# First attention: chunk sums from row exponentials, logarithms in the turned scores, values stationary, output kept turned

### What does this kernel compute?

```python
# B = 4, S = 1024, HID = 128, NH = 16, NKV = 4, HD = 64, SPLIT = 64, C = S // SPLIT = 16
scores = jnp.einsum('bhqd,bhckd->bhcqk', q, kc) * scale
w = jax.nn.softmax(scores.astype(jnp.float32), axis=-1).astype(q.dtype)
chunk_out = jnp.einsum('bhcqk,bhckd->bhcqd', w, vc)
sum_w = w.sum(axis=-1, keepdims=True)
combined = (chunk_out * sum_w).sum(axis=2)
total = sum_w.sum(axis=2)
out = combined / (total + 1e-09)
out = out.transpose(0, 2, 1, 3).reshape(B, S, NH * HD)
return out @ w_o.T

# the whole: xn = layernorm(x); x = x + attention(conv(xn)) * silu(ffn(xn)); then a second such layer
```

### Which lines change?

The row scores stay in PSUM. The maxima are turned for each tile and put on the row scores by a second product (`less_maxima`), ScalarE takes the exponentials of the rows (`exp_rows`), GpSimd halves them twice and VectorE adds up each chunk (`sum_chunks`). For four tiles at a time VectorE forms the coefficients, with the division by the total in them, ScalarE takes their logarithm, and this is turned and copied to further rows of the second operand of the turned scores, so that the exponential of a unit holds the coefficient already. The values (64 columns) are now the stationary operand and 256 columns of the exponentials the moving one; the two halves of a unit's queries go to the partitions 0 to 63 and 64 to 127 of one bank, where all eight key blocks are added up. The result is turned already and is used as it stands in the output product. The loops over sequences and heads are unrolled. Query weights are kept doubled for all heads, keys and values have two buffers by sequence, and the gate's products stand ahead of the first tile.

The diff, cut to its core; n counts tiles, u counts units, a group is four tiles of a head:

```diff
--- before.py
+++ after.py
...
+        e_turned = flat1[:, 0:RING * BANK].rearrange("p (a q) -> p a q", a=RING)
+        keys = [kst[:], flat1[:, NT * C:NT * C + NKV * S // 2].bitcast(F16).rearrange("p (k s) -> p k s", k=NKV)]
+        keys2 = [kst2[:], flat1[:, NT * C + NKV * S // 2:2 * NT * C].bitcast(F16).rearrange("p (k s) -> p k s", k=NKV)]
+        values = [vbd[:, i * NKV * S // 2:(i + 1) * NKV * S // 2].rearrange("p (k t d) -> p k t d", k=NKV, t=T)
+                  for i in range(2)]
+        att_turned = flat2[:, 0:NH * BANK].rearrange("p (h a q) -> p h a q", h=NH, a=2)
...
+        def tile_of(n):
+            return n // QT, n // T, n % QT // T, n % T
+        def slot_units(s):
+            return [2 * (s - 6), 2 * (s - 6) + 1] if 0 <= s - 6 < QT else []
...
+        def turn_bank(kind, i):
+            return 4 + turn_of[kind, i] % 2
...
-                def head(H, g, j, left):
-                    if left >= 2:
-                        pool.wait_ge(q_psum, START + (H + 1) * W1B)
-                        stage_wq(H + 2, g, j + 2, j % 2)
-                    for t in range(T):
-                        n = H * T + t
-                        w = weighted_sb[t % 2]
-                        pool.wait_ge(weighted, START + n + 1)
-                        nc.gpsimd.tensor_tensor(w[:, 0:8, :], w[:, 0:8, :], w[:, 8:16, :], ALU.add).then_inc(tree_step, 1)
-                        pool.wait_ge(tree_step, n * 3 + 1)
-                        nc.gpsimd.tensor_tensor(w[:, 0:4, :], w[:, 0:4, :], w[:, 4:8, :], ALU.add).then_inc(tree_step, 1)
-                        pool.wait_ge(tree_step, n * 3 + 2)
-                        nc.gpsimd.tensor_tensor(w[:, 0:2, :], w[:, 0:2, :], w[:, 2:4, :], ALU.add).then_inc(tree_step, 1)
-                        pool.wait_ge(tree_step, n * 3 + 3)
-                        nc.gpsimd.tensor_tensor(big2[:, t, bass.ds(g * REP * D + j * D, D)], w[:, 0, :], w[:, 1, :],
-                                                ALU.add).then_inc(chunks_summed, 1)
...
+            for n in range(B * QT):
+                w = e_rows[n % 2]
+                pool.wait_ge(rows_exped, n + 1)
+                nc.gpsimd.tensor_tensor(w[:, :, 0:32], w[:, :, 0:32], w[:, :, 32:64], ALU.add).then_inc(rows_halved, 1)
+                pool.wait_ge(rows_halved, 2 * n + 1)
+                nc.gpsimd.tensor_tensor(w[:, :, 0:16], w[:, :, 0:16], w[:, :, 16:32], ALU.add).then_inc(rows_halved, 1)
...
+            def exp_rows(n):
+                act.wait_ge(s_full, n + 1)
+                if n >= 2:
+                    act.wait_ge(z_ready, n - 1)
+                nc.scalar.activation(e_rows[n % 2][:].rearrange("p c k -> p (c k)"),
+                                     ps[:, 2 * (n % 2):2 * (n % 2) + 2, :].rearrange("p a b -> p (a b)"),
+                                     ACT.Exp).then_inc(rows_exped, 1)
+            def exp_unit(u):
+                act.wait_ge(st_psum, u + 1)
+                if u >= RING:
+                    act.wait_ge(pv_psum, u - RING + 1)
+                nc.scalar.activation(e_turned[:, u % RING, :], ps[:, turn_bank("scores", u), :], ACT.Exp).then_inc(e_ready, 1)
+            def log_coefs(group):
+                act.wait_ge(coef_ready, group + 1)
+                if group >= 1:
+                    act.wait_ge(lz_split, group)
+                nc.scalar.activation(lz[:].rearrange("p t c -> p (t c)"), coef[:].rearrange("p t c -> p (t c)"),
+                                     ACT.Ln).then_inc(lz_ready, 1)
+            def keep_outputs(group):
+                act.wait_ge(pv_psum, (group + 1) * T)
+                nc.scalar.copy(att_turned[:, group % NG // 2, group % 2, :], ps[:, 6, 0:2 * P]).then_inc(att_ready, 1)
...
+                for s in range(LAST_SLOT):
+                    units = slot_units(s)
+                    if slot_queries(s - 1):
+                        h, i = slot_queries(s - 1)
+                        qi = (b * NH + h) * 2 + i
+                        leading(qi, turn_bank("queries", qi))
+                    if s % HALF == 1 and 0 <= s - 5 < QT:
+                        log_coefs(b * NG + (s - 5) // HALF)
+                    if s % HALF == 3 and 0 <= s - 11 < QT:
+                        keep_outputs(b * NG + (s - 11) // HALF)
+                    if units:
+                        exp_unit(b * 2 * QT + units[0])
+                    if s < QT:
+                        exp_rows(b * QT + s)
+                    if units:
+                        exp_unit(b * 2 * QT + units[1])
...
+            def maxima(n):
+                dve.wait_ge(s_psum, n + 1)
+                if n >= 2:
+                    dve.wait_ge(mt_psum, n - 1)
+                nc.vector.tensor_reduce(negm[:, n % 2, :],
+                                        ps[:, 2 * (n % 2):2 * (n % 2) + 2, :].rearrange("p a (c k) -> p (a c) k", k=D),
+                                        AX, ALU.max, negate=True).then_inc(s_max, 1)
+            def fold_maxima(n):
+                _, H, _, t = tile_of(n)
+                dve.wait_ge(mt_psum, n + 1)
+                nc.vector.tensor_scalar(q2[H % 3][MAXROWS, t * P:(t + 1) * P], ps[0:NCH, 7, 0:P], 0.25, None,
+                                        ALU.mult).then_inc(m_folded, 1)
+            def sum_chunks(n):
+                dve.wait_ge(rows_halved, 2 * n + 2)
+                nc.vector.tensor_reduce(zsum[:, n % HALF, :], e_rows[n % 2][:, :, 0:16], AX, ALU.add).then_inc(z_ready, 1)
+            def coefs(group):
+                dve.wait_ge(z_ready, (group + 1) * HALF)
+                do(nc.vector.reciprocal(zinv[:], zsum[:]))
+                do(nc.vector.tensor_tensor(sumw[:], zsum[:], zinv[:], ALU.mult))
+                do(nc.vector.tensor_reduce(total[:], sumw[:], AX, ALU.add))
+                do(nc.vector.tensor_scalar(total[:], total[:], 1e-9, None, ALU.add))
+                do(nc.vector.reciprocal(tinv[:], total[:]))
+                do(nc.vector.tensor_tensor(sumw[:], sumw[:], zinv[:], ALU.mult))
+                if group >= 1:
+                    dve.wait_ge(lz_ready, group)
+                nc.vector.tensor_tensor(coef[:], sumw[:], wide(tinv[:], NCH), ALU.mult).then_inc(coef_ready, 1)
+            def split_logs(group):
+                dve.wait_ge(lz_ready, group + 1)
+                if group >= 1:
+                    dve.wait_ge(lz_psum, group)
+                do(nc.vector.tensor_copy(mhl[:, :, 0:16], lz[:]))
+                nc.vector.tensor_tensor(mhl[:, :, 16:32], lz[:], mhl[:, :, 0:16], ALU.subtract).then_inc(lz_split, 1)
+            def fold_logs(group):
+                dve.wait_ge(lz_psum, group + 1)
+                half = group % 2
+                nc.vector.tensor_copy(q2[group // 2 % 3][ZROWS, half * BANK:(half + 1) * BANK], lz_ps).then_inc(lz_folded, 1)
...
+                for s in range(-1, LAST_SLOT):
+                    n = b * QT + s
+                    if 0 <= s < QT:
+                        fold_maxima(n)
+                    if s + 1 < QT:
+                        maxima(n + 1)
+                    if slot_queries(s - 1):
+                        h, i = slot_queries(s - 1)
+                        qi = (b * NH + h) * 2 + i
+                        lesser_queries(qi, turn_bank("queries", qi))
+                    if s % HALF == 1 and 0 <= s - 5 < QT:
+                        split_logs(b * NG + (s - 5) // HALF)
+                    if 0 <= s - 1 < QT:
+                        sum_chunks(n - 1)
+                    if s % HALF == 0 and 0 <= s - 4 < QT:
+                        coefs(b * NG + (s - 4) // HALF)
+                    if s % HALF == 1 and 0 <= s - 5 < QT:
+                        fold_logs(b * NG + (s - 5) // HALF)
...
-                        nc.vector.reciprocal(places(zinv[:]), z).then_inc(inv_ready, 1)
-                        dve.wait_ge(inv_ready, n + 1)
-                        nc.vector.tensor_tensor(places(sw[:, t, :]), z, places(zinv[:]), ALU.mult).then_inc(sumw_ready, 1)
-                        dve.wait_ge(sumw_ready, n + 1)
-                        nc.vector.tensor_tensor(coef[:], sw[:, t, :], zinv[:], ALU.mult).then_inc(coef_ready, 1)
-                        dve.wait_ge(coef_ready, n + 1)
-                        dve.wait_ge(chunks_summed, n + 1)
-                        nc.vector.tensor_tensor(w[:, 12:16, :], o_ps[:, 2, 0:4, 0:D], wide(coef[:, 12:16], D),
-                                                ALU.mult).then_inc(weighted_a, 1)
-                        nc.vector.tensor_tensor(w[:, 0:6, :], o_ps[:, 0, :, 0:D], wide(coef[:, 0:6], D),
-                                                ALU.mult).then_inc(weighted_b, 1)
-                        nc.vector.tensor_tensor(w[:, 6:12, :], o_ps[:, 1, :, 0:D], wide(coef[:, 6:12], D),
-                                                ALU.mult).then_inc(weighted, 1)
-                        if left >= 1:
-                            maxima(H + 1, t)
...
+            def scores(n):
+                b, H, h, t = tile_of(n)
+                if n >= 2:
```

(169 more changed lines are left out.)

479 lines of the change are left out of this document (134 added, 345 removed).

### What did one profiled run look like?

The page is one execution under the profiler, slowest core; times in us unless marked ns, Lnnn a source line. Parts: engine busy times, 40 slices in busy tenths (PEclk is TensorE's granted clock), DMA queues, the critical chain, the costliest instruction groups (busy, mean ns, idle before and its releaser), DMA issues.

```text
span 3570.2 us, 71096 instructions
## 1 busy us (share of the span) xinstructions
PE 3161.9 (89%) x21776; PEld 2279.2 (64%) x21776; DVE 2779.2 (78%) x6051; ACT 1692.0 (47%) x3391; POOL 1647.4 (46%) x2465
## 2 busy tenths in 40 slices
PE   4999898899899898899899989759999898989898
PEld 2666666666666666666666666656776575757567
DVE  5889898598899498899678989857888564747465
ACT  4444444444443444344444444348888454545444
POOL 2578777377777277787557777600000000000000
PEclk9999999999999999999999999969999899999999
DMA  2000000000000000000000000010000000000000
GB/s 57 7 1 0 1 1 1 8 1 1 1 1 1 8 1 1 1 0 1 1 1 2 1 2 1 1 53 1 0 0 1 1 0 6 0 6 0 6 0 6
DMA packets 25381, 16.36 MB, mean 5 GB/s; under 512 B 7821, under 2 KB 23201, under 8 KB 25121
## 3 DMA queue, kind: packets, MB, share of 16 engines
q1 hardware_dynamic: 25120, 13.43, 1.4%
HBM read 11.33 MB, written 2.10 MB: 4 GB/s over the span
## 4 chain that ended last, share of the span: by engine, by line
PE 69%; DVE 23%; issue 6%; ACT 2%; DVEq 0%; POOL 0%; ACTq 0%; POOLq 0%
PE ps L1205 21%; PE ps L1437 6%; PE ps L1150 4%; PE ps L1151 4%; PE ps L1130 4%; DVE negm L801 4%; PE ps L1369 3%; DVE coef L828 2%; DVE negm L981 2%; PE ps L1378 2%; DVE weighted L832 2%; DVE weighted L834 2%; DVE zinv L824 2%; PE ps L1124 2%; PE ps L1269 2%
## 5 line engine op out<-in xcount | busy, mean ns | idle before, releaser
L1205 PEld LDWEIGHTS ps<-vcur,big 128*128 128x128 f32 x8192 | 996.5, 192 | 281.9 <-DVE weighted L832 193.9
L1205 PE MATMUL ps<-vcur,big 128*128 128x130 f32 x8192 | 1032.2, 279 | 154.7 <-DVE weighted L832 130.0
L540 ACT ACTIVATE big<-ps 128x512 f32<-128x512 f32 x1024 | 549.2, 597 | 874.5 <-PE ps L1151 874.1
L428 POOL TENSOR_TENSOR weighted<-weighted 128x512 f32<-128x512 f32 x512 | 654.0, 1277 | 372.9 <-DVE weighted L836 372.9
L801 DVE TENSOR_REDUCE negm<-ps 128x16 f32<-128x1024 f32 x512 | 622.3, 1215 | 98.6 <-PE ps L1130 98.6
L1150 PE MATMUL ps<-qhi,kst 128*128 128x512 f16 x1024 | 390.9, 382 | 21.5 <-ACT big L540 16.5
L1151 PE MATMUL ps<-q,kst 128*128 128x512 f16 x1024 | 389.9, 381 | 0.0
L430 POOL TENSOR_TENSOR weighted<-weighted 128x256 f32<-128x256 f32 x512 | 370.6, 724 | 40.2
L454 POOL COPY wq_dup<-wt 128x64 f32 (+1 forms) x32 | 7.5, 236 | 679.0 <-PE ps L1369 679.0
L1130 PE MATMUL ps<-kst,qhi 128*128 (+1 forms) x1024 | 308.6, 383 | 3.2 <-ACT big L548 3.2
L1437 PEld LDWEIGHTS ps<-vbd,big 128*128 128x128 f32 x2304 | 284.4, 192 | 41.3 <-issue 28.7
(11 more groups left out here) (220 smaller groups left out, 5638.6 us busy)
## 6 DMA issues: line engine op xcount, KB each, us to landing
x_sb<-in_L_attn_hidden_states SPq DMA_DIRECT2D x4, 512.0 KB, 6.2
big<-in_L_ffn_w SPq DMA_DIRECT2D x1, 2048.0 KB, 8.4
out_x<-x_sb SPq DMA_DIRECT2D x4, 512.0 KB, 3.2
w1e<-in_L_ffn_W SPq DMA_DIRECT2D x4, 256.0 KB
w2e<-in_L_ffn_W SPq DMA_DIRECT2D x4, 256.0 KB
big<-in_L_attn_Wqkv SPq DMA_DIRECT2D x1, 768.0 KB, 7.4
big<-in_L_attn_w_q SPq DMA_DIRECT2D x1, 512.0 KB, 6.9
big<-in_L_attn_w_o SPq DMA_DIRECT2D x1, 512.0 KB, 5.4
```

Of the source, the lines that this page charges most:

```text
L428: nc.gpsimd.tensor_tensor(w[:, 0:8, :], w[:, 0:8, :], w[:, 8:16, :], ALU.add).then_inc(tree_step, 1)
L540: nc.scalar.activation(big1[:, half, blk, :], ps[:, UNIT_BANK[half][blk], :], ACT.Exp).then_inc(e_ready, 1)
L1205: last = nc.tensor.matmul(ps[:, bank, bass.ds(place * OC, OC)], big1[:, t // HALF, blk, bass.ds(t % HALF * P, P)], vcur[:, blk, :], start= ...
```

### How long did it take before?

| what | value |
|---|---|
| time, median of 3 | 3558.88 us |
| profiled execution, its span (first to last instruction) | 3570.2 us |
| TensorE, weight loads busy | 3161.9 us (89%), 2279.2 us (64%) |
| VectorE busy | 2779.2 us (78%) |
| ScalarE, GpSimd busy | 1692.0 us (47%), 1647.4 us (46%) |
| mean granted TensorE clock | 0.967 of full speed |
| 700 to 1200 us: TensorE, VectorE, ScalarE, GpSimd busy | 449.99, 443.24, 208.49, 380.06 us of 500 |
| chain that ended last, by engine | PE 69%, DVE 23%, issue 6%, ACT 2% |

### Did it help?

Slower: a run takes 2.2% more time than it did.

| | before | after |
|---|---|---|
| median (lowest to highest), same chip | 3557.65 us (3549.91 to 3560.75) | 3634.81 us (3630.99 to 3639.41) |
| ratio to before, 95% interval | | 1.0218 (1.0202 to 1.0234) |
| profiled execution's span | 3570.2 us | 3629.1 us |
| TensorE, weight loads busy | 3161.9, 2279.2 us | 3125.1, 1616.4 us |
| VectorE, ScalarE, GpSimd busy | 2779.2, 1692.0, 1647.4 us | 2320.1, 2021.9, 1096.3 us |

The kernel became 2.2% slower, 77 us. The two executions that were profiled differ by 59 us; that of before was slower than the four that were timed. The last two rows are worked out from the starts of one operation of each tile (the reciprocal before, the chunk sums after): 0.11 us more for a tile is some 14 us a sequence, and the ends of a sequence take 4 to 7 us more.

What follows compares the result with a forecast made beforehand. The first attention's loop of maxima, fold, exponential and next scores was to set 3.5 us a tile; 128 tiles plus about 70 us make 518 us a sequence against 549, 124 us less in all: 3435 us, range 3290 to 3700.

Steps and rivals of the forecast that it cites:

- the loop would then set about 3.5 us a tile: First attention, per tile: maxima, fold, exponential and next scores form the loop that sets about 3.5 us.
- 2.8 us of VectorE for a tile: VectorE's work per tile: 1.2 us for the maxima and perhaps 1.6 us for small operations.
- 3.0 us for TensorE: TensorE's products per tile: 3.85 us one after another, 3.0 us if the two value halves run side by side.
- a sequence of before at 549 us: First attention before the change: value products from 108.8 to 2305.9 us, 2197 us, or 549 us for each of four sequences.
- the value halves side by side: Value products: two halves writing different partitions run concurrently, leaving 3.0 us of TensorE's 3.85 a tile; six in ten.
- about 70 us for filling, draining and output: Each sequence of the first attention: about 70 us on top of 128 tiles of 3.5 us, 518 us together.
- The way to the other side: Value halves run serially, TensorE stays full: 4.0 us a tile, 582 a sequence, 3690 us in all; slower given 0.30.

### Why was the prediction wrong?

The forecast was 3435 us (3290 to 3700), faster; measured were 3634.81 us against 3557.65, a ratio of 1.0218. The time lies inside the range, on the other side of before.

**Main cause.** TensorE's own work for a tile did become shorter than a tile of before: an undisturbed slot takes 3.08 us, and tiles took 3.92 us before. What took the gain back, and 77 us more, is work that VectorE does once for every four tiles. The lower part of the next queries (0.67 us) and the seven coefficient operations (2.43 us) stand in VectorE's order between one tile's maxima and the next tile's fold, which hands the maxima back to TensorE; the splitting of the logarithms stands behind the next maxima. All of it is one unbroken run of 6.9 us. TensorE, which also works in order and has row scores for two tiles only, stops for it three times (1.24, 0.41 and 0.57 us on the matmuls). Four tiles take 16.1 us, 4.03 us for each, where 13.3 us of slots and queries and 0.33 us for turning the logarithms would do. The runs show it: without coefficients and logarithms, and with the queries taken first, a tile takes 3.38 us and the kernel 0.922 of the time before. With the queries first, the logarithms all kept and one coefficient operation instead of seven, the kernel takes 0.964 of it. With the queries first alone the wait only moved to the fold (0.41 became 1.52 us), and the kernel took 1.046 of the time before, because the granted clock fell behind that wait in two of three groups of four tiles.

**The step that failed: "the loop would then set about 3.5 us a tile".** The forecast took an even loop through the maxima, the fold, the exponential and the next scores, with VectorE's work spread over it. The busy time behind it was right: 2.8 us of VectorE for a tile were forecast, and the rows give 1.23 for the maxima, 0.28 for the fold, 0.41 for the chunk sums and a quarter of 3.7 us of group work, 2.8 together. The average was the error. Before three of the four folds of a group VectorE idles (1.21, 2.17 and 1.24 us), and behind the second of them it runs nearly 7 us on end. So a tile took 4.03 us, not 3.5: 0.53 us for each of 512 tiles are 271 us. That buffers for more than two tiles would let TensorE use the idle time in advance is an argument; no run had them.

Nor does that loop set a slot that nothing disturbs: TensorE's own work does. In the run without coefficients and logarithms, with the queries first, TensorE was busy for 297.6 of 300 us at 3.38 us a tile. The forecast had 3.0 us for TensorE. With the turnings of the logarithms it would be 3.46 us (an estimate, 3.38 and a quarter of 0.33), so that 3.5 us is close to what the kernel would take without its waits is luck.

**A second slip, the other way.** The forecast put a sequence of before at 549 us, from 2197 us over four. That stretch holds four sequences but only three of the ends between them. From first tile to first tile a sequence took 567.7 us. The forecast thus took 18.5 us a sequence too few for before, 74 us, and this hid part of the first error: 271 less 74 is 197, and the time came out 200 us above the forecast.

**Right: the value halves side by side**, to which six chances in ten were given. Eight passes of 256 columns take 1.08 us; with both halves written to the same 64 partitions they take 1.94 us, and the kernel 1.126 of the time before. The Trainium skill, "TensorE: Matmul & The Clock Gate", Part 3, says that products whose outputs lie in different column groups run concurrently; this case agrees, for f32, with a factor of 1.8.

**Right: about 70 us for filling, draining and output.** A sequence takes 585 us, of which 128 tiles of 4.03 us are 516.

**The way to the other side.** The forecast named serial value halves, a tile of 4.0 us and 3690 us. The tile did take 4.03 us, but the halves ran side by side; the same length came from VectorE's run. That TensorE would be full, as in that rival, was wrong: its waits could be taken away, and then the kernel took 3292.86 us against 3570.79.

What stays open: no run kept all of the coefficient work and moved it off VectorE's path, so how much of the 8% the whole computation could have is not shown. The nearest one with all work in it, queries and splitting before the maxima, reached a ratio of 0.9949.

### What carries over to other kernels?

An average of busy time that fits a slot says little when part of the work comes once in several slots: find the longest unbroken run of an engine between two results that another engine waits for in order, and compare it with what the buffers let that engine do meanwhile. Moving an operation inside such a run brings time only if the last result that the other engine waits for comes earlier. The queries moved forward only moved the wait to the fold, which still came behind the coefficients; the splitting moved forward as well, whose result was itself awaited last, took 0.7 us off every four tiles. And a stretch with n pieces and n - 1 gaps is not n periods.

### What did the runs show of the hardware?

A change of order that did no more work made the kernel slower by 88 us, by the ratios, because the granted clock fell. With the lower part of the queries taken before the maxima, TensorE waited 1.52 and 0.57 us shortly before the value products and was busy for 2.06 of the 3 us in which they start; the clock in the 2.3 us behind was 0.52, and the eight passes took 1.98 instead of 1.08 us. This came in about two of three groups of four tiles; in the others the same two waits stood and the passes took 1.08 us. With the splitting of the logarithms moved too, the wait of 0.57 us was gone, that of 1.52 us remained, and the clock was 1.00 over 400 us. In the changed kernel waits of 1.24, 0.41 and 0.57 us left it at 1.00 over a group. Why it was two groups of three, these runs do not tell. The Trainium skill, "TensorE: Matmul & The Clock Gate", Why this matters for your kernels, advises against idle gaps between bursts of matmuls because the clock falls back; the gaps that it speaks of are longer than these waits, and the runs agree with it in the direction only.

Eight f32 passes with 64 stationary columns and 256 moving ones, half of them written to the partitions 0 to 63 and half to 64 to 127 of one bank, need 1.08 us; with all of them written to the partitions 0 to 63 they need 1.94. In the matmuls the two programs differ in the place of the output and the flags that go with it.

One of the seven coefficient operations, which adds 1e-9 to 4 numbers a partition (L790), takes 0.47 us in the changed kernel, and 0.17 us where GpSimd is idle. In 124 of 128 groups it starts during an addition of GpSimd and ends some 0.03 us behind it (912.05 and 912.03 us in the stretch shown). So 0.3 us of VectorE's long run goes with GpSimd's addition; no run took it out.
